# Score rows of the first three query tiles turned by DMA, and a cast moved from ScalarE to GpSimd

### What does this kernel compute?

```python
scores = jnp.einsum('bqhd,bkhd->bhqk', q, k) * scale
causal = jnp.tril(jnp.ones((s, s), dtype=bool))
scores = jnp.where(causal[None, None], scores, jnp.finfo(scores.dtype).min)
probs = jax.nn.softmax(scores, axis=-1)
out = jnp.einsum('bhqk,bkhd->bqhd', probs, v).reshape(b, s, d)
...
x = x + attention(xn) + x_n_times_dequantized_w(xn)
```

### What does the change do?

For query tiles 0, 1 and 2 (6 of the 36 blocks) the scores are no longer computed a second time. `seg_max` writes the masked scores with queries on the partitions to SBUF instead of back to PSUM, VectorE makes a bias of the negated maxima (`row_bias`), ScalarE takes the exponentials with that bias (`row_exp`, three pieces) and casts the high half (`row_high`), GpSimd subtracts (`row_low`), and two DMA transposes per head put both halves, 128 x 768 float16 each, where `pv` reads them (`turn_rows`). The halves ahead of the transposes have two buffers; the float32 scores have two for heads 0 and 1, and one for all later heads. The units of a head go from 9 to 8, the last of two blocks, and the masks from two of four blocks to one of four and one of one block.

The normalising multiplication moves from GpSimd to VectorE (`sum_parts`), and the cast of the result's high half from ScalarE to GpSimd (`head_halves`). The row work of heads 0 and 1 is put at the end of the stage that computes Q and K.

```diff
-            if diagonal:
+            if t < EARLY:
+                if t == 0 and n < 2:
+                    for k in range(2):
+                        wait(dve, s_js[k], 32 * JOBS // 2)
+                elif t == 0 and n > 2:
+                    wait(dve, s_row_l, n)
+                at = t * (t + 1) // 2 * P
+                nc.vector.tensor_tensor_reduce(row_scores(n)[:, at:at + w], src, later_keys[:, 512 - w:512], 1.0, -3.0e38,
+                                               ALU.add, ALU.max, dst).then_inc(s_max, 1)
+            elif diagonal:
...
+        def row_scores(n):
+            return row_first[n] if n < 2 else p32[:, LATE * P:]
+
+        def row_bias(dve, n):
+            g = n % H // HG
+            wait(dve, s_max, NSEG * n + LAST_EARLY + 1)
+            wait(dve, s_row_e, EARLY * (n - 1))
+            nc.vector.scalar_tensor_tensor(less_max[:, n % 2], mx[:, n % 2, 0, 0:EARLY], -1.0,
+                                           exp_scale[:, g:g + 1].to_broadcast([P, EARLY]),
+                                           ALU.mult, ALU.mult).then_inc(s_less, 1)
+
+        def row_exp(act, n, t):
+            wait(act, s_less, n + 1)
+            cs = slice(t * (t + 1) // 2 * P, (t + 1) * (t + 2) // 2 * P)
+            act.activation(row_scores(n)[:, cs], row_scores(n)[:, cs], ACT.Exp, bias=less_max[:, n % 2, t:t + 1],
+                           scale=scales[n % H // HG]).then_inc(s_row_e, 1)
+
+        def row_high(act, n):
+            wait(act, s_row_e, EARLY * (n + 1))
+            wait(act, s_row_l, n - 1)
+            wait(act, s_turn_h[n % 2], 16 * (n // 2))
+            act.activation(row_h[n % 2], row_scores(n), ACT.Copy).then_inc(s_row_h, 1)
+
+        def row_low(pool, n):
+            wait(pool, s_row_h, n + 1)
+            wait(pool, s_turn_l[n % 2], 16 * (n // 2))
+            nc.gpsimd.tensor_tensor(row_l[n % 2], row_scores(n), row_h[n % 2], ALU.subtract).then_inc(s_row_l, 1)
...
+            def turn_rows(n):
+                cs = slice(LATE * P, len(BLOCKS) * P)
+                wait(sp, s_pv, QT * (n - 2) + EARLY)
+                for ready, src, part, moved in ((s_row_h, row_h, p_h, s_turn_h), (s_row_l, row_l, p_l, s_turn_l)):
+                    wait(sp, ready, n + 1)
+                    sp.dma_start_transpose(part[:, n % 2, cs].rearrange("p (b s) -> p b s", s=P),
+                                           src[n % 2]).then_inc(moved[n % 2], 16)
...
             for n in range(PAIRS):
...
                 if n >= 1:
-                    low(n - 1, 2)
+                    low(n - 1, 4)
+                    if n + 1 < PAIRS:
+                        row_low(pool, n + 1)
                 if n >= 3:
-                    head_low(n - 3)
-                if n >= 2:
-                    normalise(n - 2)
+                    head_halves(n - 3)
                 low(n, 0)
                 low(n, 1)
+                low(n, 2)
+                low(n, 3)
...
+            def head_halves(n):
...
+                nc.gpsimd.tensor_copy(in_group(0, n), o32[:, n % 2]).then_inc(s_oh, 1)
                 wait(pool, s_oh, n + 1)
                 nc.gpsimd.tensor_tensor(in_group(1, n), o32[:, n % 2], in_group(0, n), ALU.subtract).then_inc(s_ol, 1)
...
             def sum_parts(n, half):
...
+                nc.vector.tensor_tensor(o32[:, n % 2, ts], total, rsum[:, n % 2, ts].unsqueeze(2).to_broadcast([P, 4, HD]),
+                                        ALU.mult).then_inc(s_c[half], 1)
...
         def attn_act(act):
-            def head_high(n):
-                wait(act, s_norm, n + 1)
...
                 exps(n, 0)
+                if 1 <= n < LAST:
+                    row_high(act, n + 1)
                 exps(n, 1)
...
+                rows(n + 2, 0)
+                high(n, 3)
+                rows(n + 2, 1)
                 exps(n, 6)
-                high(n, 3)
+                rows(n + 2, 2)
                 exps(n, 7)
...
-                        for t in {5: (0, 1, 2), 6: (3,), 7: (4, 5), 8: (6, 7)}.get(u, ()):
+                        for t in {3: (0, 1, 2), 5: (3,), 6: (4, 5), 7: (6, 7)}.get(u, ()):
                             pv(n - 1, t)
```

More of the change, by code:

```diff
@@ L34 @@
 MASKED = 2.0 ** 60
[L42 to L45, removed]
+EARLY = 3
+BLOCKS = [(j, t) for j in range(3) for t in range(3, 7)] + [(3, t) for t in range(4, 8)] + \
+         [(t, t) for t in range(3, 7)] + \
+         [(4, 5), (4, 6), (4, 7), (0, 7)] + [(5, 6), (5, 7), (1, 7), (2, 7)] + [(6, 7), (7, 7)]
+LATE = len(BLOCKS)
+BLOCKS += [(j, t) for t in range(EARLY) for j in range(t + 1)]
+DIAGONAL = 4
 SLOT = {jt: n for n, jt in enumerate(BLOCKS)}
 UNIT = 4
[L48 to L52, removed]
+UNITS = -(-LATE // UNIT)
+PW = 6 * P
+HIGHS = LATE * P // PW
 SEGMENTS = [(t, 0, 512, False) for t in range(4, QT)] + \
@@ L58 @@
 NSEG = len(SEGMENTS)
-SEGMENTS_AFTER_UNIT = [(0,), (1,), (2, 3), (4,), (5,), (6, 7), (8,), (9, 10), (11,)]
+LAST_EARLY = 6
+SEGMENTS_AFTER_UNIT = [(0,), (1,), (2, 3), (4,), (5, 6), (7, 8), (9, 10), (11,)]
 V_PIECES, F_PIECES, O_PIECES = 16, 32, 16
@@ L78, in piece_at, with unit_blocks @@
     return 8 + (p - FIRST_T) // 2, p % 2
+def unit_blocks(u):
+    return min(UNIT, LATE - u * UNIT)
 def unit_runs(u):
     runs = []
-    for k in range(UNIT):
+    for k in range(unit_blocks(u)):
         j, t = BLOCKS[u * UNIT + k]
@@ L797, in build @@
         rsum = words(23112, 16).rearrange("p (k t) -> p k t", k=2)
-        osum = words(23640, 512).rearrange("p (k t d) -> p k t d", k=2, t=QT)
         later_keys_T = words(23008, 64).bitcast(BF16)
-        later_keys = words(24152, 256).bitcast(BF16)
+        later_keys = words(24400, 256).bitcast(BF16)
         p32 = words(4096, 4608)
@@ L805, in build @@
         p_l = words(13312, 4608).bitcast(F16).rearrange("p (k n) -> p k n", k=2)
+        row_first = [words(24664, PW), words(25432, PW)]
+        row_h = [words(at, PW // 2).bitcast(F16) for at in (23128, 26200)]
+        row_l = [words(at, PW // 2).bitcast(F16) for at in (23512, 24000)]
+        less_max = words(23896, 2 * EARLY).rearrange("p (k t) -> p k t", k=2)
         o32 = words(17920, 512).rearrange("p (k t d) -> p k t d", k=2, t=QT)
@@ L832, in build @@
         s_lop = sem("probs_low_pool_ready")
+        s_less = sem("row_bias_ready")
+        s_row_e = sem("row_probs_ready")
+        s_row_h = sem("row_probs_high_ready")
+        s_row_l = sem("row_probs_low_ready")
+        s_turn_h = [sem(f"row_probs_high_turned{k}") for k in range(2)]
+        s_turn_l = [sem(f"row_probs_low_turned{k}") for k in range(2)]
         s_pv = sem("pv_tile_ready")
         s_c = [sem(f"pv_half_summed{k}") for k in range(2)]
-        s_norm = sem("head_normalised")
+        s_sum = sem("pv_sums_and_reciprocals_ready")
         s_oh = sem("o_high_ready")
@@ L844, in build @@
         s_yo = [sem(f"last_written{k}") for k in range(9)]
+        scales = []
         LAST = PAIRS - 1
@@ L1069, in qk_pool @@
                     constants(pool)
+                if n == NGRP * CH - 1:
+                    row_low(pool, 0)
+                    row_low(pool, 1)
                 wait(pool, s_pr, n + 1)
@@ L1095, in qk_act @@
                 if n == NGRP * CH - 1:
+                    wait(act, s_up, NGRP)
+                    for g in range(NGRP):
+                        scales.append(act.alloc_register(f"exp_scale_bits{g}"))
+                        act.reg_load(scales[g], exp_scale[0:1, g:g + 1].bitcast(I32))
+                    for k in range(2):
+                        for t in range(EARLY):
+                            row_exp(act, k, t)
+                        row_high(act, k)
                     v_high(act, 0)
@@ L1206, in maxima @@
                         seg_max(dve, cnt // NSEG, cnt % NSEG)
+                        if cnt % NSEG == LAST_EARLY:
+                            row_bias(dve, cnt // NSEG)
                         if cnt == NSEG - 1:
@@ L1357, in attn_sync @@
                     load_v(sp, n + 2)
+                if n == 0:
+                    wait(sp, s_pr, NGRP * CH)
+                    wait(sp, s_rot, 2 * NGRP * CH)
+                    turn_rows(0)
                 if FIRST_F <= n + AHEAD + 1 < FIRST_T:
@@ L1388, in attn_sync @@
                     store_piece(n + AHEAD - 1)
+                if n + 1 < PAIRS:
+                    turn_rows(n + 1)
                 if moved_group(n) is not None and moved_group(n)[0] < BY_PE:
@@ L1393, in attn_sync @@
             wait(sp, s_hi, HIGHS * PAIRS)
-            wait(sp, s_lop, 2 * CHUNKS * PAIRS)
+            wait(sp, s_lop, HIGHS * PAIRS)
+            wait(sp, s_row_l, PAIRS)
             def load_last(q):
@@ L1423, in attn_pool, with low @@
         def attn_pool(pool):
[L1424 to L1431, removed]
+            def low(n, h):
+                wait(pool, s_hi, HIGHS * n + h + 1)
+                cs = slice(h * PW, (h + 1) * PW)
+                nc.gpsimd.tensor_tensor(p_l[:, n % 2, cs], p32[:, cs], p_h[:, n % 2, cs],
```

(109 more changed lines are left out.)

### Where does the old version spend its time?

How to read it: one execution, slowest core, us unless ns; L and a number is a source line. 1 busy time by engine, 2 the same in 40 slices (tenths; PEclk the granted TensorE clock), 3 DMA queues, 4 the chain that set the end, 5 groups by cost and what they waited for, 6 DMA issues and landing times.

```text
span 1250.2 us, 28547 instructions
## 1 busy us (share of the span) xinstructions
PE 1238.9 (99%) x10631; PEld 680.8 (54%) x10631; DVE 952.6 (76%) x2352; ACT 790.6 (63%) x1279; POOL 839.2 (67%) x618
## 2 busy tenths in 40 slices
PE   8999999999999999999999999999999999999999
PEld 5444444444444446666666566666555666666544
DVE  7765788889895668888888888888878888887121
ACT  5664122122230159999998889888888898888600
POOL 2343333333334258999999999999999999999600
PEclk9999999999999999999999999999999999999999
DMA  8669836455733137587764333343694663441241
GB/s 320 185 136 204 203 130 193 135 161 176 204 126 112 44 77 94 70 139 108 107 159 125 119 95 115 124 153 111 145 173 126 149 175 95 112 115 54 86 143 51
DMA packets 198920, 167.15 MB, mean 134 GB/s; under 512 B 100736, under 2 KB 158592, under 8 KB 198784
## 3 DMA queue, kind: packets, MB, share of 16 engines
q1 hardware_dynamic: 182464, 149.60, 48.5%
q10 hardware_dynamic: 16320, 15.73, 4.0%
HBM read 95.68 MB, written 55.71 MB: 121 GB/s over the span
## 4 chain that ended last, share of the span: by engine, by line
PE 92%; SPq 4%; ACT 2%; DMA 1%; DVE 1%; issue 1%; ACTq 0%; DVEq 0%
PE bank L235 10%; PE bank L236 10%; PE bank L237 10%; PE bank L1639 9%; PE bank L890 9%; PE bank L1273 9%; PE bank L1274 9%; PE bank L1275 9%; PE bank L1666 6%; PE bank L1667 3%; SPq L1331 2%; PE bank L680 2%; PE bank L681 2%; PE bank L682 2%; DMA arena<-in_L_attn_wv 1%
## 5 line engine op out<-in xcount | busy, mean ns | idle before, releaser
L1428 POOL TENSOR_TENSOR arena<-arena 128x768 f16<-128x768 f32 x384 | 621.3, 1644 | 36.7 <-ACT arena L1503 32.4
L1503 ACT ACTIVATE arena<-arena 128x768 f16<-128x768 f32 x384 | 322.8, 841 | 9.7
L907 DVE CUSTOM_DVE_ANT_0 bank<-bank,arena 128x128 f32<-128x128 f32 (+3 forms) x512 | 244.7, 497 | 71.0 <-PE bank L890 70.7
L1496 ACT ACTIVATE arena<-bank 128x512 f32<-128x512 f32 x448 | 254.4, 582 | 23.7 <-PE bank L1639 23.7
L235 PE MATMUL bank<-wslot,xnT_h 128*128 128x512 f16 x632 | 239.6, 379 | 1.0 <-DVE arena L1570 1.0
L237 PE MATMUL bank<-wslot,xnT_l 128*128 128x512 f16 x632 | 238.7, 378 | 0.0
L236 PE MATMUL bank<-wslot,xnT_h 128*128 128x512 f16 x632 | 238.5, 377 | 0.0
L1639 PE MATMUL bank<-arena 98*128 98x128 f16 (+3 forms) x1152 | 219.5, 271 | 2.3 <-DMA arena<-arena 2.1
L890 PE MATMUL bank<-arena 96*128 96x512 f16 (+3 forms) x768 | 220.2, 326 | 0.0
L1072 POOL TENSOR_TENSOR arena<-arena 128x512 f32<-128x512 f32 x32 | 50.1, 1566 | 228.1 <-DVE arena L1138 228.0
L1273 PE MATMUL bank<-xnT_h,arena 128*128 128x512 f16 x512 | 194.1, 379 | 0.0
(11 more groups left out here) (129 smaller groups left out, 1602.3 us busy)
## 6 DMA issues: line engine op xcount, KB each, us to landing
arena<-in_L_attn_x SPq DMA_DIRECT2D x34, 256.0 KB, 3.1
arena<-v_scr SPq DMA_DIRECT2D x64, 130.0 KB, 2.5
q_scr<-arena ACTq DMA_DIRECT2D x64, 128.0 KB
w_scr<-arena SPq DMA_DIRECT2D x32, 256.0 KB, 3.1
arena<-q_scr SPq DMA_DIRECT2D x64, 128.0 KB, 2.6
arena<-k_scr SPq DMA_DIRECT2D x64, 128.0 KB, 2.5
wslot<-w_scr SPq DMA_DIRECT2D x16, 512.0 KB, 4.5
y_scr<-arena SPq DMA_DIRECT2D x32, 256.0 KB, 2.1
```

What stands on the lines that cost most here:

```text
L1428: nc.gpsimd.tensor_tensor(p_l[:, n % 2, cs], p32[:, cs], p_h[:, n % 2, cs], ALU.subtract).then_inc(s_lop, 1)
L1496: act.activation(p32[:, 512 * u:512 * u + 512], src, ACT.Exp, scale=scales[n % H // HG]).then_inc(s_exp, 1)
L1503: act.activation(p_h[:, n % 2, at:end], p32[:, at:end], ACT.Copy).then_inc(s_hi, 1)
```

### How fast was the old version?

| | before |
|---|---|
| median time, us | 1252.22 |
| time of the profiled execution, us | 1252.3 |
| its span, us | 1250.2 |
| TensorE matmul (PE) busy, us | 1238.9 (99%) |
| GpSimd (POOL) busy, us | 839.2 (67%) |
| VectorE (DVE) busy, us | 952.6 (76%) |
| ScalarE (ACT) busy, us | 790.6 (63%) |
| granted TensorE clock, all slices | 0.9 or more of full speed |

### What was predicted before the run?

TensorE was taken to set the pace, with GpSimd nearly full. 64 heads x 0.32 us gave at most 20 us, less 5 us for waits and the first heads: 15 us gained, 1237 us, 8 times in 10 between 1229 and 1254.

### Did it help?

Change in run time: +3.5%.

The change makes the kernel slower: 1295.89 us, median of 4 runs (1295.12 to 1297.01), against 1252.15 us; ratio 1.035, 95% interval 1.0332 to 1.0368.

The account below looks back on a forecast made before the run.

Parts of the forecast that it names:

- TensorE needs 0.32 us less a head with 6 blocks fewer: Attention stage: 768 score columns leave TensorE, saving 0.32 us a head, so it needs 11.04 us.
- GpSimd stays below that at 10.57 to 10.88 us: Attention stage: GpSimd swaps a 0.61 us multiplication for a cast costing half to all of it, staying below 11.04 us.
- ScalarE at about 10.1: Attention stage: ScalarE loses a 0.40 us cast and gains about as much from smaller exponential pieces, about 10.1 us a head.
- VectorE loses half a mask and gains two multiplications and a bias: Attention stage: VectorE loses about half a 0.68 us mask, gains two multiplications and a bias, needing about 9.8 us a head.
- have more than a head in which to land: Attention stage: the transposes have over a head's time to land, with DMA engines 0.49 busy; no cost was given.
- The 5 us taken off for waits and for the first two heads: Whole kernel: 5 us of the gain lost to engines waiting on each other and the first two heads' rows delaying the start.
- The way to slower that was named: From the third head, one row-score buffer makes VectorE await GpSimd's subtraction: 0.5 us a head, 1264 us; chance of slower 0.18.

### Why was the prediction wrong?

I forecast 1237 us, 15 us faster; the change measured 1295.89 us, 43.7 us slower.

**The main cause.** VectorE's new operation for the bias of the row exponentials, 3 columns with both tensors in SBUF, waits for GpSimd: it lasts 1.47 us by the median, where it takes 0.16 us undisturbed, and all 56 of its 62 runs that last over 0.5 us end with a GpSimd instruction, to 0.05 us. Once a head it stands in front of the rest of VectorE's work, TensorE's score banks come free late, and a steady head goes from 11.24 to 11.73 us, which is 30 of the 43.7 us. With nothing changed but the home of its scales, PSUM instead of SBUF, the operation took 0.158 us, a steady head 10.92 us, and the kernel 1269.84 us, 26.1 us less. With plain copies in place of the transposes as well (blocks not turned, the reciprocal left out) it took 1245.29 us, below the 1252.08 of before. The copies alone brought only 5.6 us. So the two costs cover each other: the transposes cost 5.6 us more than copies beside the bias wait, and 24.5 us more without it, probably because slower heads leave the queue room.

**Point by point.**

- TensorE needs 0.32 us less a head with 6 blocks fewer: right. With the scales in PSUM, and so the wait gone, the steady head was 10.92 us against 11.24, and TensorE was busy for all 175 us from 700 to 875 us. (The forecast took 11.36 us for a head, 250 us over the 22 heads it counted there; the steady one is 11.24, so its times per head are about 1% high.)
- GpSimd stays below that at 10.57 to 10.88 us, and ScalarE at about 10.1: right. The cast took 0.40 us, half to all of the 0.61 us of the multiplication as assumed; with the scales in PSUM GpSimd was busy 171.37 us of 175, which at 10.92 us a head is 10.69, and ScalarE 162.10, which is 10.1.
- VectorE loses half a mask and gains two multiplications and a bias, "about 9.8" us a head: this step failed. The sum priced the bias at next to nothing, from no row. It measured 1.47 us, and VectorE 159.56 us of 175, which at 11.73 us a head is 10.7. With its scales in PSUM VectorE was busy 153.48 of 175, which at 10.92 us is 9.6, so the rest of the term was right. That GpSimd was busy 239.32 of 250 us was read; whether the two engines get in each other's way was not asked, though the trace before had 29 VectorE subtractions of two SBUF tensors that took 0.95 to 1.76 us instead of 0.68.
- That VectorE had room, 9.5 of 11.4 us, did not make this error harmless: VectorE still had 1.0 us of idle time a head, and 0.5 us a head was lost all the same, since the wait stands between two segments that TensorE's banks wait for.
- The transposes "have more than a head in which to land": no wait of TensorE for them stands in the trace, but the sum had no term for what stands behind them. They take 2.6 us of SyncE's queue a head. Where four older transposes share the queue, a round of issues lasted 14.1 us, and TensorE waited 3.85 us for the rows of maxima; where V is stored, the two issues alone took 6.40 us. Plain copies in their place took 24.5 us off once the bias no longer waited.
- The 5 us taken off for waits and for the first two heads: too small. The first heads delayed nothing (the second of the 64 transposes of maxima starts at 453.7 us before and at 453.6 after). But even without both costs the single heads hold 12 us more than before, of which the cause stays open.
- The way to slower that was named, VectorE held up by GpSimd's queue through the single buffer of row scores: the two engines were right, the mechanism was not. VectorE never waits for GpSimd by a semaphore in the list of waits from 520 to 1130 us. The bias waits for GpSimd work that it doesn't depend on, and this shows only as a long duration.

### What carries over to other kernels?

Before a small VectorE operation is added beside a busy GpSimd, look where its operands live: with two tensors in SBUF it can last as long as GpSimd's work under way (1.47 us by the median here; 6.52 us once, when the same operation was added to the kernel before), with one of them in PSUM it takes its own 0.16 us. Such a wait is no idle time in the profile; look for a group whose mean is far above what its size asks for, and for its end against the other engine's. And price a transfer by the queue that issues it too: what stands behind it in that queue may be what TensorE waits for.

### What was not expected of the hardware?

- The wait of one VectorE instruction outlasted several GpSimd instructions in a row: with the bias operation added to the kernel before it lasted 6.52 us once, with GpSimd subtractions of 1.61 us.
- One cause hid the other: with the bias wait in place the transposes were worth 5.6 us, without it 24.5 us; the scales in PSUM and the copies together brought 50.6 us where the single edits add up to 31.6.
- Exponentials on ScalarE, in place in SBUF with a bias per row, 128, 256 and 384 columns, took 0.40, 0.49 and 0.60 us; one of 512 columns out of PSUM without a bias took 0.58.
